# A two-block metaformer on one core: 18 late scatters ahead of the first results, 71 expert slots, and the order of waits in the recurrence

**Profiler page.** The page is one execution under the profiler, slowest core; times in us unless marked ns, Lnnn a source line. Parts: engine busy times, 40 slices in busy tenths (PEclk is TensorE's granted clock), DMA queues, the critical chain, the costliest instruction groups (busy, mean ns, idle before and its releaser), DMA issues. The chain is left out here.

```text
span 2188.8 us, 47803 instructions
## 1 busy us (share of the span) xinstructions
PE 1756.6 (80%) x11055; PEld 1511.1 (69%) x11055; DVE 1469.4 (67%) x6056; ACT 1256.2 (57%) x3198; POOL 1189.8 (54%) x1844
## 2 busy tenths in 40 slices
PE   6967788886676647999989995777865579999995
PEld 5956687885454436999979994546754468878884
DVE  6964889985878853444434443996249977777776
ACT  4754999982544414566646652554446666655554
POOL 5855777760477775777765555887455600002220
PEclk9989999996555558999999997889976689999998
DMA  5021444431222164333322223871922100000004
GB/s 160 0 69 44 122 121 121 121 102 60 61 86 83 59 160 101 86 90 89 86 83 73 74 62 92 239 227 39 216 75 57 40 1 0 0 1 1 0 0 155
DMA packets 247587, 178.06 MB, mean 81 GB/s; under 512 B 93415, under 2 KB 213541, under 8 KB 247468
## 3 DMA queue, kind: packets, MB, share of 16 engines
q1 hardware_dynamic: 230060, 142.71, 24.5%
q0 software_dynamic: 17408, 34.00, 4.7%
HBM read 123.76 MB, written 54.97 MB: 82 GB/s over the span
## 5 line engine op out<-in xcount | busy, mean ns | idle before, releaser
L1172 POOL DMA_INDIRECT sorted_tokens<-pending x256 | 251.8, 983 | 148.3 <-issue 76.2
L1765 PEld LDWEIGHTS banks<-small 128*128 128x128 f32 x1536 | 192.8, 191 | 63.6 <-issue 32.3
L1765 PE MATMUL banks<-small 128*128 128x128 f32 x1536 | 225.1, 283 | 12.5 <-ACT small L1799 8.5
L1846 POOL COPY work_again<-small 128x128 f32 x128 | 38.2, 299 | 349.1 <-DVE small L1829 349.1
L398 PE MATMUL banks<-ident,small 128*128 128x128 f32 x640 | 120.6, 306 | 118.2 <-ACT small L385 69.8
L1756 PE MATMUL banks<-ab_tiles,small 128*128 (+1 forms) x768 | 209.0, 382 | 1.1 <-DVE small L2029 1.1
L385 ACT ACTIVATE small<-small 128x128 f32<-128x128 f32 x384 | 161.7, 483 | 33.7 <-POOL small L362 32.3
L1650 POOL DMA_INDIRECT choices<-small x144 | 143.9, 999 | 67.5 <-issue 40.4
L398 PEld LDWEIGHTS banks<-ident,small 128*128 128x128 f32 x640 | 78.0, 159 | 146.8 <-issue 69.5
L359 POOL TENSOR_TENSOR small<-small 128x4 f32<-128x4 f32 x160 | 165.9, 1037 | 0.1
L1801 ACT ACTIVATE small<-small 128x128 f32<-128x128 f32 x256 | 79.2, 309 | 145.3 <-DVE small L1820 145.3
(11 more groups left out here) (290 smaller groups left out, 4896.2 us busy)
## 6 DMA issues: line engine op xcount, KB each, us to landing
small<-L_conv_protein_pair SPq DMA_DIRECT2D x128, 256.0 KB
rows<-sorted_tokens SPq DMA_DIRECT2D x72, 262.0 KB, 3.1
ab_tiles<-choices SPq DMA_DIRECT2D x32, 512.0 KB, 4.0
work_again<-L_conv_protein_pair SPq DMA_DIRECT2D x32, 512.0 KB, 7.4
x_tiles<-x SPq DMA_DIRECT2D x32, 256.0 KB, 3.5
scratch<-x SPq DMA_DIRECT2D x32, 256.0 KB, 2.9
after_mixture<-x_tiles SPq DMA_DIRECT2D x32, 256.0 KB, 2.3
work_again<-after_mixture SPq DMA_DIRECT2D x32, 256.0 KB, 2.8
```

Source lines behind the costliest of these rows:

```text
L1172: return pool.indirect_dma_start(out=self.sorted, out_offset=bass.IndirectOffsetOnAxis(ap=where[:, n % AHEAD // BATCH, n % BATCH * G + t, ...
L1765: last = pe.matmul(cell.sums(par, g)[:, s, :], cell.v_w[:, g, :], cell.h[:, 1 - par, s, :], start=False, stop=True, skip_group_check=True)
```

**Starting point.**

| what | us |
|---|---|
| median of 3 executions | 2198.13 |
| the three executions | 2198.13, 2198.61, 2189.75 |
| the profiled execution, its own time | 2190.82 |
| its span, first to last instruction | 2188.8 |
| experts, from the first rows' load to the next stage | 828.7 to 1350.2 |
| recurrence, from its first instruction to the last h | 1774.6 to 2146.9 |
| granted TensorE clock over the span | 0.872 |

**Reference program.**

```python
# mixture: 16384 tokens, 8 experts, each token goes to the 2 with the largest logits
top_p, top_idx = lax.top_k(softmax(xt @ Wr + br), 2)
weights = top_p / top_p.sum(-1, keepdims=True)
h = gelu(xe @ W1[e] + b1[e])            # hidden size 512
y = h @ W2[e] + b2[e]
out = weights[0] * y[top 0] + weights[1] * y[top 1]

# recurrence over T = 1024 steps of 32 sequences (h, c start at 0)
i, o = sigmoid(xi + h @ V_i), sigmoid(xo + h @ V_o)
g = tanh(xg + h @ V_c)
c = h * c + i * g
h = o * tanh(c)
```

**Change tried.** In `experts`, POOL sends 18 late scatters ahead of slot 0 in place of 8, the rest with slots 0 to 30 in place of 0 to 37, and there are 71 slots in place of 72. `engine_loop` gets a straight-line tail for counts that are not a multiple of the unrolling: slots 64 to 70 now follow the loop as such. The unrolled part of POOL's loop shrinks from 40 slots to 32. In the pass with stores, DVE's wait for `saved` and the increment stand ahead of the wait for tanh. And ACT applies a sigmoid to one column ahead of the first pass, after a wait for that column.

```diff
--- before.py
+++ after.py
@@ -40,6 +40,9 @@
             for u in range(unroll):
                 for stage, l in stages:
                     stage(i * unroll + (u - l), (u - l) % unroll)
+        for t in range(total // unroll * unroll, total):
+            for stage, l in stages:
+                stage(t - l, (t - l) % unroll)
     for t in range(total, total + lag):
         for stage, l in stages:
             if 0 <= t - l < total:
@@ -1111,7 +1114,7 @@
         return [(lambda n, u: self.norm.turn(pe, n, u), 9)]
 
 SLOT = G * P
-SLOTS = 2 * NP_ * NC_ // SLOT + EXPERTS
+SLOTS = 2 * NP_ * NC_ // SLOT + EXPERTS - 1
 TAIL = 3
 ROW = E + TAIL
 SHARE, COPY, FIRST = range(E, ROW)
@@ -1122,7 +1125,7 @@
 REGION = NP_ * NC_ + SLOT
 BATCH = 4
 SENT_EARLY = GROUPS - LATE
-LATE_SLOTS = 38
+LATE_FIRST, LATE_SLOTS = 18, 31
 PENDING = AHEAD * G * 2 + AHEAD * G * ROW
 FULL_SLOTS = 2 * SENT_EARLY * G * P // SLOT - (EXPERTS - 1)
 
@@ -1643,7 +1646,7 @@
 
                     def send(s, u):
                         if isinstance(s, int) and s < LATE_SLOTS:
-                            send_late(2 * G + (3 * s + 1) // 2, 2 * G + (3 * s + 4) // 2)
+                            send_late(LATE_FIRST + (3 * s + 1) // 2, LATE_FIRST + (3 * s + 4) // 2)
                         mixed.ready(pool, s)
                         pool.sem_inc(paced_pool, 1)
                         for t in range(G):
@@ -1652,10 +1655,10 @@
                                 out_offset=bass.IndirectOffsetOnAxis(ap=where[:, u, t:t + 1], axis=0),
                                 in_=y[u % 4][:, t, :], in_offset=None, bounds_check=2 * NP_ * NC_ - 1,
                                 oob_is_err=False).then_inc(sent[u % 4], 16)
-                    send_late(0, 2 * G)
+                    send_late(0, LATE_FIRST)
                     engine_loop(pool, SLOTS, 8, [(send, 0)], peel=LATE_SLOTS)
                     for u in range(4):
-                        pool.wait_ge(sent[u], G * 16 * SLOTS // 4)
+                        pool.wait_ge(sent[u], G * 16 * len(range(u, SLOTS, 4)))
 
                 @block.scalar
                 def _(act):
@@ -1822,10 +1825,10 @@
                     forget(k, par, 1)
                 elif not last:
                     forget(k + 1, 1 - par, 0)
-                self.bounded.ready(dve, n)
                 if self.stores:
                     self.saved.free(dve, n)
                     dve.sem_inc(cell.paced, 1)
+                self.bounded.ready(dve, n)
                 self.stepped.done(dve.tensor_tensor(cell.h[:, par, s, :], o, cell.g[:, s, :], ALU.mult))
 
         forget(0, 0, 0)
@@ -2050,6 +2053,8 @@
 
             @block.scalar
             def _(act):
+                act.wait_ge(zeroed, 1)
+                act.activation(cell.met, cell.ones, ACT.Sigmoid)
                 for run in (warm, main, more):
                     run.read.open(act)
                 warm.scalar(act, 0)
```

**Effect.** The kernel now needs 1.6% less time.

| what | before | after |
|---|---|---|
| median of 4 executions, us | 2193.94 | 2155.98 |
| lowest and highest, us | 2185.28, 2198.61 | 2149.32, 2160.40 |
| the profiled execution, its own time | 2190.82 | 2160.19 |
| its span | 2188.8 | 2158.4 |
| its experts, POOL's first scatter there to the next stage | 521.55 (828.66 to 1350.21) | 500.80 (835.45 to 1336.25) |

The ratio to the kernel before is 0.9839, with a 95% interval from 0.9808 to 0.9870: 35 us less, between 29 and 42; the two medians are 38.0 apart. The forecast was 2159.0 with a range from 2148 to 2172, and 35.2 us less. The two stages that the change touches are 20.8 and 18.2 us shorter in the profile, 39.0 in all, while the spans differ by 30.4.

What follows compares the result with a forecast made beforehand. PE was taken to bound the experts, one chain across PE, ACT and DVE the recurrence. Gains of 35.2 us gave 2155.6 from the profiled execution, 2162.9 from the median; the middle, 2159, was forecast, range 2148 to 2172.

Steps and rivals of the forecast that it cites:

- The stall ahead of slot 41: Experts: PE waits for rows as slot 41's load waits for late scatters; goes in full, 13.1 us (bounds 10.5 and 13.1).
- slow restart: Experts: after the 10.5 us wait PE restarts at its lower clock level, making up the rest of the 13.1 us.
- POOL's lag: Experts: results start behind their being ready, peak 15.4 us before, 14.8 in slot 28 after; four buffers bear 17.9.
- One slot less: End of the experts: PE paces it, so everything after moves forward by one slot, 6.8 us.
- the odd start: Layout: `hidden[1]`, two buffers `y` and the stage before's norms start at an odd word; taken as 0 us.
- The table loads: Recurrence, first pass: seven of ACT's eight loads go, the added one is hidden; 8.3 us, upper end 9.0.
- The wait for the copied state: Recurrence, second pass: moved ahead of tanh's wait, step 2.83 to 2.72 us; 7.0 us gained, bounds 0 and 9.6.
- POOL's collision: Second pass: POOL's copies stretch DVE's L1820 from 291 up to 378 ns; some 0.04 us should stay on the chain.
- The sum: All gains against the profiled execution: 13.1 + 6.8 + 8.3 + 7.0 = 35.2 us.
- Loads in the loop: Rival, first pass: the load stays in every iteration and one more stands ahead; 2167 us, 7%.
- the second pass at 2.83: Rival, recurrence: the step stays near 2.83 us as PE's work or POOL's copies come next; 2166 us, 12%.
- longer weight loads: Rival, experts: odd start of `hidden[1]` lengthens PE's weight loads; at 40 ns each 2204 us, slower than before; 2%.

Runs made afterwards that it cites:

- the repeated run: The changed kernel, unaltered, run once more beside runs of the kernel before: median 2149.67 us, ratio 0.9855 (0.9820 to 0.9890).

**Why the prediction was right, point by point.**

- **The stall ahead of slot 41** goes in full, 13.1 us, as the second products show (19.9 with the slot). The late scatters alone show the same, slow restart included. The restart was slow by the clock: in the kernel before it is granted at 0.50 from 1110 to 1118 us, around the end of the wait.
- **POOL's lag** was forecast at 14.8 us in slot 28 and is 15.7 there (1061.38 against 856.2 + 28 x 6.77), its highest. Most of the 0.9 is the start, where PE's first product by W2 comes 14.1 us behind POOL's first scatter and not 15.1. That the four buffers would bear it was right, but their limit was put too low: 17.9 forecast, 21 to 22.5 measured. The step that failed there was to count DVE's wait as PE's.
- **One slot less** gives the 6.8 us, in the same sum; the straight-line tail and the odd start cost nothing.
- **The table loads** go, all seven inside the pass, and the added one is hidden. The forecast was 8.3 us with 9.0 as upper end; the first pass is 9.3 shorter. The loads' own share was sized well: the sigmoid alone gives 8.0, and an iteration's end without a load costs 0.30 us over the iteration there (21.74 less 8 x 2.68), near the 0.32 taken from the second pass. The rest is a term that the forecast didn't have: in the changed kernel that end costs only 0.18 (21.62 less 21.44), and with 71 slots alone the first pass is 0.75 us shorter with its loads in place. The layout of `small` isn't the cause, as iterations take 21.61 to 21.64 with the three words added; the cause is open.
- **The wait for the copied state** was forecast at 7.0 us and gives 8.9. The step that failed is the term for POOL's collision: a step takes 2.68 us and not 2.72. The collision is still there (L1821 takes up to 0.43 us beside a copy), but DVE has the time for it. The upper end, 9.6, was missed as an iteration's end costs 0.40 over the iteration (21.84 less 21.44), 0.32 before.
- **The sum** was 35.2. By the traces it is 39.0, by the ratio 35 (29 to 42), again 32 (24 to 39) in the repeated run: the difference of 3.8 between forecast and trace is 0.9 at the start and end of the experts and 2.9 in the recurrence. That the median of 2155.98 lies so near to 2159.0 owes something to luck: two of its four executions are of the long ones, and the repeated run has 2149.67, near the low end of the range. Single parts alone gave ratios whose product is 0.9935 x 0.9973 x 0.9965 x 0.9951 = 0.9825. One by one the ratios size no part well: for the order of the waits they give 14 us (9 to 19.5) where the trace has 8.9, for the late scatters 8 (1.5 to 14) where it has 13.6 to 14.1. What each part is worth is read from the traces.
- **The rivals.** Loads in the loop, the second pass at 2.83 and longer weight loads are each refuted by a row above. The Trainium skill's figure of 2.66 us for a switch of tables ("ScalarE: Activation LUTs", What ACT_TABLE_LOAD costs) is not what this chain paid, and these loads brought no other table, since sigmoid and tanh share one: (185.38 - 177.35) / 7 = 1.15 us per load with the sigmoid alone, and (184.63 - 176.06) / 7 = 1.22 between the two kernels with 71 slots, a little under the load's own 1.283. Its rule that loads are placed per block ("ScalarE activation tables: per-element evaluation and per-set limits", Table sets in the compiler and the runtime) agrees with the trace only if a loop entered with its table in place counts as needing none.

**What to carry to other kernels.**

Compare two loops of the same program that differ in one thing: their step times price a wait or a load better than any single row. Count table loads per iteration, not per program; a one-column activation ahead of a loop can take them all out. And where an engine waits for two things, put the wait that is long met first, so that its cost falls into the other's time. Last, run each part alone before a gain is put down to it: 1.3 of the first pass's 9.3 us were not the table loads'.

**What the runs showed of the hardware that was not expected.**

- The granted clock fell to 1.2 GHz in the last products of an untouched stage in 4 of 14 profiles, and the next stage's first product came at 519.9 to 523.4 us there and at 510.7 to 512.9 in the other ten, some 10 us earlier, a quarter of the effect studied. The two spans, of one profile each, differ by 30 us where the stages concerned give 39.
- A semaphore wait that was met long ago, with its increment, cost DVE's queue 0.12 to 0.14 us (0.34, 0.48 and 0.60 us from tanh's start to the product's with none, one and two of them).
- A step across the end of a loop's body took 0.23 to 0.36 us more than the others with bodies of 8 or 16 steps (0.14 at the first pass's last one), and 2.4 to 2.5 more with one of 32.
- In the recurrence PE took 0.11 us from start to start for a record of a product by V (128 columns) and 0.215 for one by U (256 columns), at the full granted clock.
